# Context projections at the end of the expert layers, and query and output products as three rounded products, in a four-layer gated cross-attention network

## The edit

Three things are changed.

1. The context part of an attention layer (`context_part`: projections of keys and values and, in layer 1, the norm of the context and of the keys) is no longer in the preparation of layers 1, 2 and 3 but at the end of the feed-forward layer before; `keysT` and `values` get fixed places in SBUF (`homes`) that outlive that layer. Layer 0 keeps it in its preparation. In layer 1 the norm and the transposition of the context go into the routing part of the layer before.
2. In layers 1 and 2 the output product, in layer 2 the query product too, becomes a sum of three rounded products. ScalarE writes the rounded copies of the weights, VectorE the rests; VectorE also subtracts once more for each product of values (`values_low`), and the PSUM bank is given back after that.
3. In the wide layers the keys are no longer padded with zeros to 128 rows and two heads: a score product takes 64 rows and one head, twice as many. The narrow layers mask their keys four times per chunk, not eight. The addition of the output bias to x goes from the preparation to the attention part, batch by batch (not in layer 1).

```diff
 def ffn_layer(env, scope, n, following):
+    ahead = t["ahead"] = None if following is None else context_part(env, following, tables, t["work"], False)
...
         def _(pe):
             credits[0](pe)
             r_tensor(pe)
-            e_tensor(pe, r_biases)
+            e_tensor(pe, between)
+            if ahead:
+                t["banks_left"](pe)
+                ahead["tensor"](pe)
...
         def _(dve):
             e_vector(dve)
+            if ahead:
+                ahead["vector"](dve)
...
+# context_part
+    def tensor(pe):
+        if own:
+            values_after(pe)
+            own_keys(pe)
+        elif hd == 64:
+            for j in range(len(v_list)):
+                key_products(pe, j)
+                value_products(pe, j)
+        else:
+            keys_first(pe)
+            values_after(pe)
...
 # routed_experts, vector
+        ahead = t["ahead"] if t["ahead"] and t["ahead"]["between"] else None
         for j in range(0 if not shared else 2 * TILES, 2 * TILES):
+            if ahead and j % 2 == 0:
+                ahead["values_out"](dve, j // 2)
             combine(j)
...
+    def banks_left(pe):
+        pe.wait_ge(sems["hidden_out"], UNITS * OUT + HIDDEN0)
+        pe.wait_ge(sems["result_out"], RESULTS + RESULT0)
+        pe.wait_ge(sems["turned_out"], BLOCKS + 2)
...
 # attend
+                if t["split_q"]:
+                    terms = ((t["wqh"], xT), (t["wqh"], t["xl"]), (t["wql"], xT))
...
-                        last = nc.tensor.matmul(psum[:, 2 * (g % 2) + j // 2, j % 2 * 2 * keys:(j % 2 + 1) * 2 * keys],
-                                                qT[b % 2][:, c, rows], keysT[:, c, b, :, :], start=True, stop=True)
+                        for odd in range(2):
+                            part = slice(hd * odd, hd * odd + hd)
+                            last = nc.tensor.matmul(psum[:, 2 * (g % 2) + odd, j * keys:(j + 1) * keys],
+                                                    qT[b % 2][part, c, rows], keysT[part, c, b, :],
+                                                    start=True, stop=True)
...
+                if t["split_o"]:
+                    terms = ((attT, t["woh"]), (t["attL"], t["woh"]), (attT, t["wol"]))
...
+            def values_low(h, m):
+                dve.wait_ge(sems["att_out"], h * AV + m + 1)
+                c = h % 2 * CH + 2 * m
+                nc.vector.tensor_tensor(t["attL"][:, c:c + 2, :],
+                                        spare("values", h * AV + m).rearrange("p (c s) -> p c s", c=2),
+                                        attT[:, c:c + 2, :].bitcast(F32), ALU.subtract).then_inc(sems["att_low"], 1)
```

More of the change, by code:

```diff
@@ L139, in build @@
         rstd = resident("rstd", [P, TILES])
+        with ExitStack() as room:
+            parts = {("a2", k): room.enter_context(nc.sbuf_tensor(f"a2_{k}_home", [P, 8, D], F32R)) for k in ("woh", "attL")}
         context_w = resident("context_w", [P, 4 * DC * D * 2])
-        env = dict(nc=nc, context_w=context_w, dram=dram, sem=sem, psum=psum, x=x, ident=ident, half=half, zero=zero, half32=half32, ctxT=ctxT, tg=tg,
+        homes = shared_room(nc, stages)
+        homes.update(parts)
+        resident("arena", [P, ARENA])
+        env = dict(nc=nc, context_w=context_w, homes=homes, dram=dram, sem=sem, psum=psum, x=x, ident=ident, half=half, zero=zero, half32=half32, ctxT=ctxT, tg=tg,
                    rank=rank, stats=stats, mv=mv, var=var, rstd=rstd)
@@ L155, in build @@
             env["x_stats_ready"] = True
+            env["context_ready"] = kind == "f" and following[0] == "a"
             clear_semaphores()
@@ L169, in context_weight_loads, with shared_room @@
     return [(v, env["dram"][f"{ATTN[n]['name']}_{w}"]) for w, v in context_weights(env, n).items()]
+def shared_room(nc, stages):
+    homes = {}
+    for kind, n in stages:
+        cfg = (ATTN if kind == "a" else FFN)[n]
+        name = cfg["name"]
+        if kind == "a":
+            keys = cfg["keys"]
+            narrow = cfg["hd"] == 16
+            rows = [("values", [keys, NBATCH, HEADS // 2, 64] if narrow else [keys, NBATCH, HEADS, 64], F32),
+                    ("keysT", [P, DC, NBATCH, 4, keys] if narrow else [P, 8, NBATCH, keys], F32)]
+            if narrow:
+                rows += [("kT", [P, DC * NBATCH * CTX], F32), ("kr", [P, DC * NBATCH * CTX], F32)]
+            takes = [rows]
+        elif cfg.get("routed"):
+            hc = UNIT // P // (2 if cfg["act"] == "silu" else 1)
+            takes = [[(f"{k}{q}", [P, hc, BLOCK], F32R) for k in ("hidden_h", "hidden_l") for q in range(2)]
+                     + [(f"block_rows{q}", [P, BLOCK // P, D], F32) for q in range(2)]
+                     + [(f"w1{k}{q}", [P, DC, UNIT], F32R) for k in "hl" for q in range(2)]
+                     + [(f"w2{k}{q}", [P, hc, D], F32R) for k in "hl" for q in range(2)],
+                     [("ctx", [CTX, NBATCH, D], F32)]]
+        else:
+            takes = [[(k, [P, DC, TOKENS], F32R) for k in ("xh", "xl")]
+                     + [(f"w1{k}{q}", [P, DC, UNIT], F32R) for k in "hl" for q in range(2)]
+                     + [("w2h0", [P, UNIT // P, D], F32R)]]
+        for rows in takes:
+            with ExitStack() as room:
+                for k, shape, dt in rows:
+                    homes[name, k] = room.enter_context(nc.sbuf_tensor(f"{name}_{k}_home", shape, dt))
+    return homes
@@ L398, in vector @@
         emit_statistics(nc, dve, x, env, sems["stats1"], sems["var_done"], ready=env["x_stats_ready"])
+        own = t["ahead"] is not None and t["ahead"]["own"]
+        if own:
+            t["ahead"]["normalise_start"](dve)
         dve.wait_ge(sems["rstd_done"], 1)
@@ L707, in sync @@
         run(sp, body)
+        if t["ahead"]:
+            sp.wait_ge(t["turned"], NBATCH)
+            t["ahead"]["load"](sp)
     def gpsimd(pool):
@@ L845, in vector, with operands_left @@
         run_ahead(dve, first, second)
+    def operands_left(engine):
+        engine.wait_ge(sems["product"], 4 * U * CHUNKS + PROD0)
+    def banks_left(pe):
+        pe.wait_ge(sems["activated"], HB * U * CHUNKS + (HC if silu else HB))
+        pe.wait_ge(sems["added"], 4 * U * CHUNKS + ADD0)
+    t["operands_left"], t["banks_left"] = operands_left, banks_left
     def tensor_credits(pe):
@@ L899, in routed_experts @@
     PER_UNIT = 32
-    block_rows = [sb(f"block_rows{s}", [P, BT, D]) for s in range(2)]
+    home = lambda k: [env["homes"][name, f"{k}{q}"] for q in range(2)]
+    hidden_h, hidden_l, block_rows = home("hidden_h"), home("hidden_l"), home("block_rows")
+    w1h, w1l, w2h, w2l = home("w1h"), home("w1l"), home("w2h"), home("w2l")
     block_T = [sb(f"block_T{s}", [P, DC, BLOCK]) for s in range(2)]
@@ L1283, in vector @@
                 combine(j)
+        ahead = t["ahead"] if t["ahead"] and t["ahead"]["between"] else None
         for j in range(0 if not shared else 2 * TILES, 2 * TILES):
+            if ahead and j % 2 == 0:
+                ahead["values_out"](dve, j // 2)
             combine(j)
+        for j in range(0 if not shared else TILES, ahead["value_parts"] if ahead else 0):
+            if shared or j >= TILES:
+                ahead["values_out"](dve, j)
         if not t["last"]:
@@ L1401, in prepare_layer @@
     later = t["loads"]
-    added_row = sb("added_row", [P, D])
     sems = {k: env["sem"](f"{name}k_{k}") for k in (
[L1404 to L1413, removed]
+        "loaded", "later", "chain", "gated_row", "stats", "stats2", "var_done", "rstd_done", "applied", "row_added",
+        "x_normed", "x_turned", "x_out", "x_low", "wq_high", "wo_high", "wq_low", "wo_low")}
+    x_read = "x_low" if t["split_q"] else "x_out"
     x_bank = lambda b: psum[:, b % 2, :].rearrange("p (c s) -> p c s", c=DC)
-    key_banks = lambda b: slice(4 * (b % 2), 4 * (b % 2) + 2)
     with nc.Block() as block:
@@ L1419, in _ @@
         def _(sp):
+            if here:
+                here["load"](sp)
             for dst, src in loads:
@@ L1475, in _ @@
-            for j, (w, c, half) in enumerate(k_list):
-                if j >= 4:
-                    pe.wait_ge(sems["k_out"], j - 3)
-                for k in range(DC):
-                    last = nc.tensor.matmul(k_bank(j), w[:, k, c * P:(c + 1) * P],
-                                            source[:, k, half * HALF:(half + 1) * HALF],
-                                            start=(k == 0), stop=(k == DC - 1))
-                last.then_inc(sems["k_ready"], 1)
-            if not own:
-                pe.wait_ge(sems["k_out"], len(k_list))
-                turn_x()
@@ new lines, in _ @@
+            if here:
+                here["keys_first"](pe)
+                pe.wait_ge(here["keys_done"], here["key_parts"])
+            for b in range(NBATCH):
+                pe.wait_ge(sems["x_normed"], b + 1)
+                if b >= 2:
+                    pe.wait_ge(sems[x_read], b - 1)
+                for c in range(DC):
+                    for h in range(TPB):
```

(41 more changed lines are left out.)

677 lines of the change are left out of this document (400 added, 277 removed).

## The program it belongs to

```python
for n in range(4):
    x = x + tanh(g_xattn[n]) * xattn_n(layernorm(x), ctx)
    x = x + tanh(g_ffn[n]) * ffn_n(layernorm(x))

def xattn_2(query, context, mask, Wq, bq, Wk, bk, Wv, bv, Wo, bo):
    q = (query @ Wq + bq).reshape(B, 256, 16, 64)
    k = (context @ Wk + bk).reshape(B, 77, 16, 64)
    v = (context @ Wv + bv).reshape(B, 77, 16, 64)
    energy = einsum('bqhd,bkhd->bhqk', q, k) / 8
    attention = softmax(where(mask, energy, -1e9))
    return einsum('bhqc,bchd->bqhd', attention, v).reshape(B, 256, 1024) @ Wo + bo
```

## The kernel as it stood

| what | value |
|---|---|
| time, median of 3 runs (lowest, highest) | 2231.88 us (2228.36, 2233.27) |
| profiled execution: its own time, its span | 2221.68 us, 2219.8 us |
| busy in the span: TensorE, VectorE, ScalarE, GpSimd | 1795.6, 1277.3, 1015.1, 456.4 us |
| granted TensorE clock, mean of the span | 0.905 |
| TensorE busy from 600 to 800 us (attention layer 1) | 186.51 of 200 us, clock 0.97 |
| TensorE, VectorE busy from 1340 to 1600 us (mostly attention layer 2) | 226.88, 177.54 of 260 us |
| end of VectorE's last work in expert layer 1 | 1265.2 us |

### One profiled run, no edit

The page is one execution under the profiler, slowest core; times in us unless marked ns, Lnnn a source line. Parts: engine busy times, 40 slices in busy tenths (PEclk is TensorE's granted clock), DMA queues, the critical chain, the costliest instruction groups (busy, mean ns, idle before and its releaser), DMA issues. The chain is left out here.

```text
span 2219.8 us, 31174 instructions
## 1 busy us (share of the span) xinstructions
PE 1795.6 (81%) x11180; PEld 1434.0 (65%) x11180; DVE 1277.3 (58%) x2211; ACT 1015.1 (46%) x1826; POOL 456.4 (21%) x379
## 2 busy tenths in 40 slices
PE   3996899938399996399999099998699759879895
PEld 2663799813277773299999048886367536558884
DVE  5784377554345553278887446765633569734653
ACT  1561477404377762167675034453233225424750
POOL 2002300234523321500000620000300223332014
PEclk9997899969799997599999599999689979979998
DMA  2005377430000003456664400000100000064753
GB/s 75 1 1 203 137 228 234 142 95 0 0 1 1 1 1 120 171 182 228 208 224 150 146 18 1 1 1 12 44 1 1 16 11 1 5 241 146 233 160 100
DMA packets 118544, 196.60 MB, mean 89 GB/s; under 512 B 24369, under 2 KB 84701, under 8 KB 117324
## 3 DMA queue, kind: packets, MB, share of 16 engines
q1 hardware_dynamic: 108922, 169.86, 23.0%
q0 software_dynamic: 9216, 25.18, 3.5%
q10 hardware_dynamic: 288, 0.00, 0.0%
HBM read 143.36 MB, written 51.64 MB: 88 GB/s over the span
## 5 line engine op out<-in xcount | busy, mean ns | idle before, releaser
L1058 PE MATMUL psum<-f_block_h_sb,f_w1h_sb 128*128 128x256 f32 x736 | 215.0, 292 | 28.3 <-DVE f_block_l_sb L1216 12.1
L1045 POOL DMA_INDIRECT f_w_sb<-sorted_y,f_rows x96 | 93.1, 970 | 638.4 <-DMA sorted_y<-f_result_sb 600.4
L1058 PE MATMUL psum<-f_block_l_sb,f_w1h_sb 128*128 128x256 f32 x736 | 210.9, 287 | 0.0
L1058 PE MATMUL psum<-f_block_h_sb,f_w1l_sb 128*128 128x256 f32 x736 | 210.7, 286 | 0.0
L1068 PE MATMUL psum<-f_w2h_sb,f_hidden_h_sb 128*128 128x256 f32 x644 | 187.7, 292 | 2.1 <-DVE f_hidden_l_sb L1216 1.2
L1068 PE MATMUL psum<-f_w2h_sb,f_hidden_l_sb 128*128 128x256 f32 x644 | 182.1, 283 | 0.0
L1068 PE MATMUL psum<-f_w2l_sb,f_hidden_h_sb 128*128 128x256 f32 x644 | 182.1, 283 | 0.0
L1832 PE MATMUL psum<-a_xT_sb,a_wq_sb 128*128 128x256 f32 x640 | 158.6, 393 | 16.8 <-DMA a_seen_sb<-in_seen 6.0
L1058 PEld LDWEIGHTS psum<-f_block_h_sb,f_w1h_sb 128*128 128x128 f32 x736 | 143.7, 195 | 36.9 <-issue 29.7
L1988 ACT ACTIVATE a_probsT_sb<-psum 77x1024 f32<-77x1024 f32 (+1 forms) x128 | 130.9, 1023 | 63.2 <-PE psum L1881 61.0
L1153 ACT ACTIVATE f_hidden_sb<-psum,f_b_sb 128x256 f32<-128x256 f32 x276 | 116.1, 472 | 76.2 <-PE psum L1058 76.0
(11 more groups left out here) (282 smaller groups left out, 4056.2 us busy)
## 6 DMA issues: line engine op xcount, KB each, us to landing
f_w_sb<-in_f_w SPq DMA_DIRECT2D x161, 512.0 KB, 5.3
sorted_x<-f_nothing_sb SPq DMA_DIRECT2D x3, 5888.0 KB, 21.3
f_block_rows_sb<-sorted_x SPq DMA_DIRECT2D x69, 256.0 KB, 2.8
sorted_y<-f_result_sb SPq DMA_DIRECT2D x69, 256.0 KB, 2.2
f_w_sb<-in_f_w SPq DMA_DIRECT2D x23, 256.0 KB, 4.0
residual<-in_x SPq DMA_DIRECT2D x1, 2048.0 KB
context_w<-in_a_wk SPq DMA_DIRECT2D x2, 1024.0 KB, 5.1
context_w<-in_a_wv SPq DMA_DIRECT2D x2, 1024.0 KB, 7.7
```

The costliest lines, as they stand in the source:

```text
L1045: nc.gpsimd.indirect_dma_start(gathered[j % RING], None, ys, bass.IndirectOffsetOnAxis(ap=t["rows"][:, col:col + 1], axis=0)).then_inc(sem ...
L1058: last = nc.tensor.matmul(hid_ps(q)[:, m, :], w, rhs, start=(j == 0), stop=(j == len(parts) - 1))
```

## Timing with the edit

The kernel now needs 2.9% less time.

| | kernel before | kernel after |
|---|---|---|
| time, median of 4 runs on the same chip (lowest, highest) | 2230.12 us (2221.73, 2233.27) | 2164.67 us (2164.12, 2165.94) |
| ratio after/before, 95% interval | | 0.9713 (0.9685, 0.9741) |
| profiled execution: its own time, its span | 2221.68, 2219.8 us | 2165.94, 2164.1 us |
| busy: TensorE, VectorE, ScalarE, GpSimd | 1795.6, 1277.3, 1015.1, 456.4 us | 1780.7, 1287.5, 999.4, 442.0 us |
| granted TensorE clock, mean of the span | 0.905 | 0.901 |

The kernel is 65.5 us faster by the medians, inside the range but 29 us above the forecast of 2136 us. The two profiled executions are 55.7 us apart: that of before was the fastest of its four runs, that of after the slowest.

What follows compares the result with a forecast made beforehand. TensorE was taken to set the pace in the wide attention layers, a chain of projections on TensorE and VectorE in the preparations. Gains of 31 + 3 + 16 + 8 + 29 + 9 = 96 us gave 2136 us, range 2095 to 2185.

Steps and rivals of the forecast that it cites:

- The four on the preparations: Preparations of all four attention layers: gains of 31 us (third), 3 us (second), 16 us (last) and 8 us (first), 58 us together.
- the two on the products of the wide attention layers: Wide attention layers: 29 us from rounded instead of plain products and 9 us from scores in halves, 38 us together.
- products moved into idle time: Before the third attention layer: 47 us of key and value products fill TensorE's idle time during VectorE's additions; 31 us gained.
- Layer 1: moved, not hidden: Second attention layer: its key chain moves into an expert layer whose shared experts keep TensorE busy; about 3 us gained.
- The narrow layers: First and last attention layers: eight fewer masked key copies each, at 0.8 us, and the row addition; 8 and 16 us gained.
- rounded products 29 us: Wide attention: three rounded products take 357 ns instead of a plain one's 432 ns; three sets of 128 give 29 us.
- half-row scores 9 us: Wide attention: scores in two halves of 64 rows seem to overlap, as read from the narrow layers' records; about 9 us gained.
- the rival: Wide attention: banks wait for VectorE's added subtraction, TensorE stalls 1.5 us per half-batch; with other failures about 2260 us; slower 0.04.

## Afterwards

### Why the prediction was right, and its gain too high

Forecast were 96 us, measured 65.5 us by the medians. The forecast was a sum of six terms. The four on the preparations, 58 us together, came out at 62.3 us by the stages; the two on the products of the wide attention layers, 38 us together, came out at a loss of 3.9 us. Another 3.7 us that the forecast didn't have were lost in the narrow attention parts. The stages are those of the two profiled executions, which are 55.7 us apart and not 65.5 us.

**The main cause of the gain: products moved into idle time, forecast 31 us, measured 35 to 36 us.** TensorE had idled 56 us from the end of expert layer 1's products on, mostly while VectorE added the gathered rows, and then did 47 us of key and value products for attention layer 2. In the kernel after these products run during the additions: in the 46.9 us from 1208.6 us on TensorE is busy 44.3 us, and the expert layer grew by 1.2 us only. With this one part put back into the preparation the kernel took 2199.3 us instead of 2164.7 us, and the preparation 61.9 us instead of 25.3 us. The argument was right; the forecast had allowed 33 us from the additions' end to the attention's first load, and it takes 29 us.

**Layer 1: moved, not hidden; forecast 3 us, measured 2 us.** The first expert layer has shared experts that keep TensorE at work to its end. It grew by 88.6 us, and the preparation behind it shrank by 90.6 us.

**The narrow layers: forecast 24 us, measured 24 us, in part by luck.** The forecast took 8 us for the first attention layer, the bias-row addition among them, and 16 us for the last, with eight masked key copies of 0.8 us each that fall away in both: 6.4 us per layer. The measured 11.7 and 12.5 us come mostly from the bias rows, and the two errors cancel. The addition on GpSimd, 9 us long, held one VectorE instruction in each layer: in the first a copy, so that the mean of 0.8 us was one held copy of 9.1 us and many short ones, in the last a product (9.94 us, its twin 1.44 us). Undisturbed, eight copies take 3.7 us. With the addition back in these two preparations, and the copies still halved, the kernel took 2182.1 us, 17.5 us more, and the preparation of the first layer took 39.0 us instead of 27.8 us: 8.5 us of hold, and 2.9 us because TensorE's products behind it ran at a granted clock of 0.55 and not 1.00. That this is as long as in the kernel before (39.5 us) is chance, since there the copies were twice as many. The Trainium skill, "SBUF — State Buffer", section "SBUF: two separate sides", says that GpSimd shares a pair of ports with those VectorE instructions that run in a two-port mode or read two operands from SBUF, under an exclusive lock that is held for a whole instruction; the trace agrees with the hold: eight copies took 12.21 us beside an addition of 8.82 us, and 3.69 us without it. Which mode the copies ran in no run shows.

**The step that failed: rounded products 29 us and half-row scores 9 us.** The wide attention parts became 2.6 and 1.3 us longer. The shortfall of 42 us (38 forecast, 3.9 lost) has three parts, worked out from stages of single executions by undoing the order first and then the rounded products:

- *The order of TensorE's work, 20 us, not seen in the forecast.* The diff also puts the query products of the wide layers behind the first half of the transposes of the probabilities (`if queries_at(s) and small:` ahead of `turn(s, 0)`, and `if queries_at(s) and not small:` behind it, lines that the shortened diff doesn't show). These transposes need a bank that ScalarE is still emptying, or probabilities that VectorE is still scaling; TensorE waits 0.8 to 0.9 us where it used to do 1.9 us of query products. With the old order back the kernel took 2150.1 us instead of 2164.7 us, and the two attention parts 247.0 and 209.6 us instead of 257.2 and 219.2 us. This is the largest loss, 14.6 us by the medians, 19.8 us by the stages. Not all of it is the order's alone: in layer 2 the subtraction that comes with the rounded output product is needed for it too (see the rival below). With plain products, and so without that subtraction, the same swap cost 10.5 us by the medians, and by the stages 3.4 us in layer 1 and 2.4 us in layer 2.
- *The half-row scores, no gain: 9 us forecast, and parts that are 8.4 us longer, mostly for other reasons.* One group's scores are sixteen records (eight products) of 64 rows and 77 or 78 columns now, and were eight padded ones (four products) of 128 rows and 154 or 156 columns: 1.05 us from start to start, and 1.06 us before. Per record that is 66 and 132 ns, so half the rows saved nothing, and the columns are as many in all. The forecast read an overlap from the narrow layers' records of 64 rows and 308 columns and carried it to 77 columns. In the narrow layers four such records take 0.72 us, 0.58 ns per column against 0.85 ns here, so the overlap is there and didn't carry over. That the weight loads leave no room for it (sixteen take 0.97 of the 1.05 us) fits, but no run tests it. With both the old order and plain products the two parts were still 2.4 and 6.0 us longer than before; of this about 1.5 us per part are slower batches. Most of the rest is a lower granted clock: at the start of layer 2 the first query products took 6.20 us at 0.59 instead of 3.72 us at 1.00, where TensorE used to come straight from 27.6 us of value products, and in layer 1 a stretch near the end ran at 0.68 instead of 1.00.
- *The rounded product, 60 ns saved and not 75 ns.* A plain product of 256 columns takes 432 ns, three rounded ones in the attention 372 ns (48 of them in 5.93 us, 124 ns each, not the 119 ns of the expert layer's rows). With the old order this is worth 24.3 us in the attention parts (10.0 and 14.3 us), 5 us under the forecast.

The three sum to the shortfall, 19.8 + 17.4 + 4.7 = 41.9 us, as they must, being differences of the same stages.

**What the total says of the rounded products.** They gain time in the attention and give it back in the preparation, where their weights and x must be split: 4.1 us in layer 1 and 12 us in layer 2. With plain products and all else as in the kernel after, the kernel took 2165.4 us against 2164.7 us; with the old order, 2154.9 us against 2150.1 us, with overlapping intervals. So the rounded products as such are worth nothing that can be measured in the total.

**The rival in part.** The way to a slower end named a stall of 1.5 us per half-batch, from VectorE's added subtraction holding a bank. Without that subtraction (the rests of the attention values left out of the output) attention 1 took 258.9 us against 257.2 us, its steady batch the same 28.52 us; attention 2 took 208.5 us against 219.2 us. In layer 1 the subtraction costs nothing that can be seen; in layer 2, with the new order, it costs 10.7 us. There the list of waits names no such bank; what falls without the subtraction is the wait for VectorE's probabilities, from 7.2 to 2.6 us, and TensorE's busy time, by 5.5 us for the same products. So it was VectorE's time more than the bank. With the old order back, batches of layer 2 take 24.37 us with the subtraction, as long as in the new order without it (24.32 us; in the kernel after 25.7 us on the mean): by the waits, the query products in between cover the later probabilities. TensorE then waits for the bank 3.9 us in all, 13 times.

### What to carry to other kernels

Look for idle time of the engine that a coming stage needs, and for work there that doesn't depend on what the idle time waits for: 47 us of products fitted whole into a gather. Before a product is made cheaper, read what fills each of the engine's waits: an engine that works in order can lose by a swap of two groups (15 us here) most of what cheaper groups gain (24 us here), and what the preparation pays for them (16 us here) belongs in the sum. Undo suspects one at a time, and compare what each gives back: the order and the subtraction cost layer 2 about 10 us only as a pair. A mean of several instructions can hide one that was held: look at the instructions of a group one by one before a count is multiplied by its mean.

### What the runs showed of the hardware

- A GpSimd addition over 128x4096 elements (8.8 to 9.0 us) stopped VectorE's masked copies for 8.5 us. In the preparation of the last attention layer of the kernel before, a VectorE product of two operands took 9.94 us beside it, where its twin took 1.44 us; the addition itself took 9.88 us there, having started while the twin still had 1.2 us to run.
- Half the rows with half the columns took half the time, and twice as many records were needed (66 and 132 ns per record, above). A weight load of 64 rows has a mean of 189 ns, as one of 128 rows had (190 ns). The Trainium skill, "TensorE: Matmul & The Clock Gate", section "LDWEIGHTS (loading the stationary operand)", has the time of a load go by its columns alone; the trace agrees with these two numbers. The Trainium skill, "TensorEngine Tiling (Array Packing)", section "Theoretical Speedup", has up to a factor of 2 for a dimension of 64 or less; no such gain is seen here with 77 and 78 columns (1.05 against 1.06 us per group), and part of it with the narrow layers' 308 columns (0.58 against 0.85 ns per column).
- The clock was lower behind a short wait. In attention layer 2 of the kernel after TensorE waited 0.49 us for ScalarE and, 2 us later, 0.91 us for VectorE, and the rounded products behind that started 0.21 us apart instead of 0.12 us. Windows of the same kernel, ahead of that wait and behind it, with the granted clock (third number from the end) at its upper level, 2.4 GHz, and then near its lower one, 1.2 GHz:

```profile
1389.00:1391.90 2.90, 2.90 (x33) 2.82 (x34) 2.87 (x6) 1.19 (x2) 0.00 (x0) 1.00 0.02 6
1395.30:1397.80 2.50, 2.50 (x15) 2.50 (x14) 2.43 (x4) 0.00 (x0) 0.00 (x0) 0.55 0.01 3
```

  So waits can cost more than their own length: the mean granted clock of the two wide attention parts was 0.94 and 0.95 in the kernel after, and 0.96 and 0.98 with the old order, where the same records were busy 7.0 us less in all. The order alone doesn't do it: with plain products the new order had 0.97 and 0.98.
